# A vision block's first normalized tiles, turned in 32x32 blocks on VectorE and moved between partitions by transfers

## What was changed

The normalized tiles of an image are turned by VectorE in blocks of 32x32 into `block_turned`. In it each block is turned, but still stands in the partitions that it had. Sixteen transfers for each image, SBUF to SBUF, each of 32 partitions with 1 KB (32 KB), move the blocks to their partitions in `quad_turned`. The high and the low part are then read from there, one instruction for each half of the channels. Both buffers lie in space of `u` that later holds other data, so sets follow one another: the block turns of image b wait for the transfers of image b-1, and its transfers for the low parts of b-1. The splits of the first three images stand later in the lists of ScalarE and VectorE, the block turns stand where VectorE's split stood, and the split of the fourth stands in the loop of the second image's attention stage.

```diff
@@ sync
+            def spread_blocks(b):
+                sp.wait_ge(blocks_ready, CH * (b + 1))
+                if b >= 1:
+                    sp.wait_ge(xnlo_ready, CH * b)
+                for a in range(QUADS):
+                    for j in range(QUADS):
+                        sp.dma_start(
+                            quad_turned[j * QUAD:(j + 1) * QUAD, a, :, :, :].rearrange("p c t s -> p (c t s)"),
+                            block_turned[a * QUAD:(a + 1) * QUAD, j, :, :, :].rearrange("p c t s -> p (c t s)")
+                        ).then_inc(xt_in[b], 16)
...
-            for d in range(D):
+            for d in range(D - 1):
                 load_x(3, d)
+            spread_blocks(0)
+            load_x(3, D - 1)
             sp.wait_ge(qkvlo_ready, CH)
...
             sp.dma_start(chan_sb.rearrange("p v n -> p (v n)"), chan).then_inc(chan_in, 16)
+            for b in range(1, B):
+                spread_blocks(b)
@@ tensor
-            def xt(b):
-                for p in range(PAIRS):
-                    pe.wait_ge(xn_ready, TT * b + PAIR * (p + 1))
-                    ...
-                    turn(XT_BANKS[p], xn, p).then_inc(xt_done, 1)
...
                 tok_mix(b, 2)
-                xt(b - 1)
                 tok_mix(b, 3)
             dft_m()
             for j in range(TT):
                 qkv(0, j)
-            xt(B - 1)
@@ scalar
             def xn_split(b):
-                for p in range(PAIRS):
-                    act.wait_ge(xt_done, PAIRS * b + p + 1)
-                    copy(xn_hi[:, b, :, pair_cols(p)], turned(XT_BANKS[p]), xnhi_ready)
+                act.wait_ge(xt_in[b], 16 * XT_MOVES)
+                for c in range(CH):
+                    copy(in_quads(xn_hi, b, c), by_token(c), xnhi_ready)
...
             for b in range(B):
                 if b + 1 < B:
                     x_split(b + 1, 2)
-                if b >= 1:
-                    xn_split(b - 1)
                 h_out(b)
...
                     x_split(b + 2, 1)
+                if 1 <= b < B - 1:
+                    xn_split(b - 1)
...
-            xn_split(3)
+            xn_split(2)
             k_exp(0)
...
                 g_split(b - 1)
+                if b == 1:
+                    xn_split(3)
                 k_exp(b)
@@ vector
+            def turn_blocks(b):
+                dve.wait_ge(xn_ready, TT * (b + 1))
+                if b >= 1:
+                    dve.wait_ge(xt_in[b - 1], 16 * XT_MOVES)
+                for c in range(CH):
+                    nc.vector.transpose(block_turned[:, :, c, :, :].rearrange("p j t s -> p t j s"),
+                                        xn[:, :, c * P:(c + 1) * P].rearrange("p t (j s) -> p t j s", j=QUADS)
+                                        ).then_inc(blocks_ready, 1)
...
                 if b >= 1:
-                    xn_lo_split(b - 1)
+                    turn_blocks(b - 1)
                 stats1(b)
...
                 if b == 2:
                     uv_center(1)
+                if 1 <= b < B - 1:
+                    xn_lo_split(b - 1)
             proj_scale()
             c2_scale()
             m_join()
-            xn_lo_split(3)
+            xn_lo_split(2)
             m_lo_split()
+            turn_blocks(3)
             layernorm1(0)
             c2_lo_split()
             for b in range(1, B):
...
                 g_lo_split(b - 1)
+                if b == 1:
+                    xn_lo_split(3)
                 layernorm1(b)
```

More of the change, by code:

```diff
@@ L58 @@
 TOK_BANKS = (None, (6, 7), (0, 1), (2, 3))
-XT_BANKS = (4, 5)
 DFT_U_BANK, DFT_V_BANK, DFT_M_BANK = 6, 7, 4
@@ L76 @@
 HALF_LINE = 16
+QUAD = 32
+QUADS = P // QUAD
+XT_MOVES = QUADS * QUADS
 WARM_UP = 9
@@ L122, in build @@
         xn_lo = sb("xn_lo", [P, B, CH, T], F32R)
+        block_turned = u[:, B - 1, :, :].rearrange("p t n -> p (t n)").rearrange(
+            "p (j c t s) -> p j c t s", j=QUADS, c=CH, t=TT)
+        quad_turned = u[:, B - 2, :, :].rearrange("p t n -> p (t n)").rearrange(
+            "p (a c t s) -> p a c t s", a=QUADS, c=CH, t=TT)
         lead_w = u[:, B - 1, :, :].rearrange("p t n -> p (t n)")[:, 0:CH * C + C]
@@ L173, in pair_cols, with by_token, in_quads @@
             return slice(PAIR * p * P, PAIR * (p + 1) * P)
+        def by_token(c):
+            return quad_turned[:, :, c, :, :].rearrange("p a t s -> p t a s")
+        def in_quads(t, b, c):
+            return t[:, b, c, :].rearrange("p (t a s) -> p t a s", t=TT, a=QUADS)
         def pair(t, b, p):
@@ L215, in build @@
                              "m_raw", "m_ready", "mhi_ready", "mlo_ready"))
-        bn1_ready, mv1_ready, st1_ready, r1_ready, nm1_ready, xn_ready, xt_done, xnhi_ready, xnlo_ready = (
-            sem(n) for n in ("bn1_ready", "mv1_ready", "st1_ready", "r1_ready", "nm1_ready", "xn_ready", "xt_done",
-                             "xnhi_ready", "xnlo_ready"))
+        bn1_ready, mv1_ready, st1_ready, r1_ready, nm1_ready, xn_ready, blocks_ready, xnhi_ready, xnlo_ready = (
+            sem(n) for n in ("bn1_ready", "mv1_ready", "st1_ready", "r1_ready", "nm1_ready", "xn_ready",
+                             "blocks_ready", "xnhi_ready", "xnlo_ready"))
+        xt_in = [sem(f"xt_in{b}") for b in range(B)]
         qkv_done, ksq_ready, qsq_ready, k_ready, q_ready, v_ready = (
@@ L350, in turn @@
                 return mm
-            def xt(b):
-                for p in range(PAIRS):
-                    pe.wait_ge(xn_ready, TT * b + PAIR * (p + 1))
-                    if b >= 1:
-                        pe.wait_ge(xnlo_ready, PAIRS * (b - 1) + p + 1)
-                    if b == B - 1 and p == 0:
-                        pe.wait_ge(m_raw, 1)
-                    turn(XT_BANKS[p], xn, p).then_inc(xt_done, 1)
             def xt2(b):
@@ L399, in dft_m @@
                 pe.wait_ge(uv_ready, 2 * 2)
-                pe.wait_ge(xnlo_ready, PAIRS * (B - 2) + 1)
                 for m in range(CH):
@@ L413, in qkv @@
                 if j == 0:
-                    pe.wait_ge(xnlo_ready, PAIRS * (b + 1))
+                    pe.wait_ge(xnlo_ready, CH * (b + 1))
                 if n == 0:
@@ L481, in q_turn @@
                 if b == 0:
-                    pe.wait_ge(xnlo_ready, PAIRS * B)
+                    pe.wait_ge(m_raw, 1)
                 else:
@@ L695, in normalize1 @@
                     if b >= 1:
-                        act.wait_ge(xt_done, PAIRS * (b - 1) + t // PAIR + 1)
+                        act.wait_ge(blocks_ready, CH * b)
                     nc.scalar.activation(xn[:, t, :], h[:, b, t, :], ACT.Identity, bias=nm1[:, b, 0, t:t + 1],
@@ L1116, in xn_lo_split @@
             def xn_lo_split(b):
[L1117 to L1120, removed]
+                for c in range(CH):
+                    dve.wait_ge(xnhi_ready, CH * b + c + 1)
+                    nc.vector.tensor_tensor(in_quads(xn_lo, b, c), by_token(c), in_quads(xn_hi, b, c).bitcast(F32),
                                             ALU.subtract).then_inc(xnlo_ready, 1)
+            def turn_blocks(b):
+                dve.wait_ge(xn_ready, TT * (b + 1))
+                if b >= 1:
+                    dve.wait_ge(xt_in[b - 1], 16 * XT_MOVES)
+                for c in range(CH):
+                    nc.vector.transpose(block_turned[:, :, c, :, :].rearrange("p j t s -> p t j s"),
+                                        xn[:, :, c * P:(c + 1) * P].rearrange("p t (j s) -> p t j s", j=QUADS)
+                                        ).then_inc(blocks_ready, 1)
             def layernorm1(b):
```

## The computation

```python
# x (4, 512, 256, 4) float32
h = einsum('bhid,oi,od->bho', x, weighted_sum, weight)        # (4, 512, 256)
n = layernorm(h)
xn = rmsnorm(n) * scale1
q, k, v = xn @ qkv_w.T                                        # 16 heads of 16
q, k = exp(-0.5 q*q), exp(-0.5 k*k)
kv = einsum('bhnd,bhne->bhde', k, v)
out = q @ kv / (q . sum(k) + 1e-6)
x1 = n + gamma * (out @ proj_w.T + proj_b)
h1 = h + x1 + gamma * (gelu(rmsnorm(x1) * scale2 @ conv1_w.T + conv1_b) @ conv2_w.T + conv2_b)
result = h1 + real(ifft(fft(layernorm(h1)) @ w_freq)) + ffn_bias
```

## Where the time went without the edit

| | before |
|---|---|
| median time of 3 runs | 188.77 us (188.66 to 188.99) |
| the profiled execution's own time | 188.69 us |
| its span | 187.0 us |
| TensorE matmul busy | 181.5 us (97%) |
| VectorE busy | 141.4 us (76%) |
| ScalarE busy | 114.0 us (61%) |
| GpSimd busy | 32.8 us (18%) |
| transfers | 14.91 MB in 5200 packets |

### One profiled run, no edit

The page is one execution under the profiler, slowest core; times in us unless marked ns, Lnnn a source line. Parts: engine busy times, 40 slices in busy tenths (PEclk is TensorE's granted clock), DMA queues, the critical chain, the costliest instruction groups (busy, mean ns, idle before and its releaser), DMA issues.

```text
span 187.0 us, 3490 instructions
## 1 busy us (share of the span) xinstructions
PE 181.5 (97%) x1346; PEld 171.1 (92%) x1346; DVE 141.4 (76%) x278; ACT 114.0 (61%) x224; POOL 32.8 (18%) x36
## 2 busy tenths in 40 slices
PE   7799999999999999999999999999999999999994
PEld 7699998999999898989988999888998999999993
DVE  0479765969698555983981996999884995898994
ACT  4096649967472895672387378999796633622220
POOL 3344050140611200000002000201130200020571
DMA  5986869737200000000000000000000001101106
GB/s 186 342 307 230 307 225 390 257 123 245 96 0 4 0 0 0 4 0 0 0 4 0 0 0 4 4 0 0 4 0 0 4 0 56 56 4 51 61 5 224
DMA packets 5200, 14.91 MB, mean 80 GB/s; under 512 B 704, under 2 KB 960, under 8 KB 5184
## 3 DMA queue, kind: packets, MB, share of 16 engines
q1 hardware_dynamic: 5184, 14.69, 22.1%
HBM read 12.59 MB, written 2.10 MB: 79 GB/s over the span
## 4 chain that ended last, share of the span: by engine, by line
PE 81%; DMA 6%; DVE 5%; ACT 2%; POOL 1%; SPq 1%; issue 1%
PE ps L290 18%; PE ps L291 18%; PE ps L292 18%; PE ps L348 7%; PE ps L433 4%; PE ps L429 4%; PE ps L431 4%; DMA x_ring<-lead 4%; PE ps L455 4%; DMA x_ring<-x 2%; DVE xlo_ring L1055 2%; PE ps L494 2%; POOL r L966 1%; SPq L250 1%; PE ps L405 1%; ACT xhi_ring L659 1%
## 5 line engine op out<-in xcount | busy, mean ns | idle before, releaser
L659 ACT ACTIVATE xhi_ring<-x_ring 128x512 fp32r<-128x512 f32 (+1 forms) x36 | 27.2, 770 | 6.0 <-DMA x_ring<-lead 3.6
L290 PE MATMUL ps<-wtok_hi,xhi_ring 128*128 128x256 f32 x96 | 26.9, 281 | 0.0
L292 PE MATMUL ps<-wtok_lo,xhi_ring 128*128 128x256 f32 x96 | 26.7, 278 | 0.0
L291 PE MATMUL ps<-wtok_hi,xlo_ring 128*128 128x256 f32 x96 | 26.7, 278 | 0.0
L659 ACT ACTIVATE xn_hi<-ps 128x512 fp32r<-128x512 f32 x24 | 13.1, 594 | 11.7 <-PE ps L348 11.7
L796 ACT ACTIVATE x_ring<-ps,vecs 128x512 f32<-128x512 f32 x16 | 11.0, 685 | 14.2 <-PE ps L292 14.0
L290 PEld LDWEIGHTS ps<-wtok_hi,xhi_ring 128*128 128x128 f32 x96 | 18.0, 188 | 0.0
L292 PEld LDWEIGHTS ps<-wtok_lo,xhi_ring 128*128 128x128 f32 x96 | 18.0, 188 | 0.0
L291 PEld LDWEIGHTS ps<-wtok_hi,xlo_ring 128*128 128x128 f32 x96 | 18.0, 188 | 0.0
L290 PE MATMUL ps<-c_hi,xhi_ring 128*128 128x256 f32 x64 | 18.0, 281 | 0.0
L291 PE MATMUL ps<-c_hi,xlo_ring 128*128 128x256 f32 x64 | 17.8, 278 | 0.0
(11 more groups left out here) (144 smaller groups left out, 543.9 us busy)
## 6 DMA issues: line engine op xcount, KB each, us to landing
x_ring<-x SPq DMA_DIRECT2D x12, 512.0 KB, 4.2
out<-h SPq DMA_DIRECT2D x7, 256.0 KB, 2.0
x_ring<-lead SPq DMA_DIRECT2D x3, 512.0 KB, 7.5
wtok<-conv_w SPq DMA_DIRECT2D x2, 512.0 KB, 4.4
wtok<-qkv_w SPq DMA_DIRECT2D x1, 768.0 KB, 5.4
x_ring<-lead SPq DMA_DIRECT2D x2, 256.0 KB, 4.5
k<-lead SPq DMA_DIRECT2D x1, 512.0 KB, 5.4
x_ring<-chan SPq DMA_DIRECT2D x1, 512.0 KB, 3.7
```

The costliest lines, as they stand in the source:

```text
L290: nc.tensor.matmul(bank_ap, w_hi, m_hi_, start=first, stop=False)
L291: nc.tensor.matmul(bank_ap, w_lo, m_hi_, start=False, stop=False)
L292: return nc.tensor.matmul(bank_ap, w_hi, m_lo_, start=False, stop=last)
L659: nc.scalar.activation(dst, src, ACT.Copy).then_inc(done, 1)
```

## Expected

TensorE, busy without a gap, was taken to bound the kernel. About 4 us came off, but late centring and a late mask made the sum about 3.5 us lost: 192.3 us, range 187 to 197.

## On the chip

Slower: a run takes 7.4% more time than it did.

| | before | changed |
|---|---|---|
| median time | 188.88 us (188.66 to 189.1, 4 runs) | 202.82 us (202.4 to 203.62, 4 runs) |
| ratio to before | 1 | 1.0743, 95% interval 1.0703 to 1.0784 |
| span of the profiled execution | 187.0 us | 200.7 us |
| TensorE matmul busy | 181.5 us | 185.4 us |
| VectorE busy | 141.4 us | 145.7 us |

The account below looks back on a forecast made before the run.

Parts of the forecast that it names:

- TensorE's turns come off the path: Four sets of eight turns leave TensorE's chain, 3.5 us, plus a short wait in the first set: about 4 us removed.
- Block turns on VectorE: Two added block turns for each image on VectorE, estimated at 1.3 us per image from a neighbour with as many elements.
- A set of sixteen transfers takes 8 us: Each image's 16 transfers in one queue: about 6 us to issue at 0.37 us apart, some 2 us to land.
- What an 8 us set would have cost: ScalarE's third-image copy waits for transfers near 69 us; VectorE's work behind it puts the key-value mask near 77.5 us.
- The places of the loss: TensorE's product at 57.84 waits for centring until about 58 us; later TensorE waits nearly 3 us for the key-value mask.

## Review

### Why the prediction was wrong

It was forecast that the kernel gets slower, to 192.3 us with a range of 187 to 197; it took 202.82 us. The direction was right, the size was a quarter of the measured one.

- **TensorE's turns come off the path, 3.5 us and a short wait: right, and lost again as forecast.** All four sets are gone. With the transfers left out and all else of the change in place the kernel still took 190.0 us, ratio 1.0072, so VectorE's added work and order alone ate the gain.
- **Block turns on VectorE, 1.3 us for each image: right.** They took 1.30 us. They and their place cost about 1.5 us more than the turns on TensorE had given: without transfers the second key-value product started at 85.54 us, before at 84.01.
- **A set of sixteen transfers takes 8 us: this is the term that was mis-sized, and the step that failed.** It was worked out from two loads issued 0.37 us apart, 6 us for sixteen, and 2 us to land. The landing was about right, 1.8 us by the median and 1.8 to 2.8 us for the last of a set. But an issue of these transfers takes 0.59 us and the next comes after 0.63: 10.1 us for sixteen, 11.3 to 12.3 us for a set from the first issue to the last landing. The sets do not overlap, so four errors of 3.3 to 4.3 us, 15.7 us in all, stand one behind another in the chain; slack took part of them, and the kernel came out 10.5 us above the forecast. The 0.37 us was also the distance behind an issue of 0.33 us; the second of the same two loads took 0.44 us, and at the start of the kernel before six loads went out 0.43 to 0.48 us apart. With 0.47 us sixteen issues come to 7.5 us, nearer but still short; no row of the kernel before shows a transfer of this kind. That sixteen issues in a row make a set too long is the main cause of the measured outcome: with the same bytes in eight transfers, all else the same, the kernel took 190.27 us, with four 189.84, with sixteen 202.82.
- **What an 8 us set would have cost was probably too high.** With eight issues a set took about 6.4 us, and the kernel 190.3 us, no more than with no transfers at all. The forecast's chain had ScalarE's copies of the third image wait for a set of 8 us, and the mask at 77.5 us; with eight issues the copy did not wait, at 66.7 us, and the mask started at 74.3 us (75.5 with four issues, whose profiled execution ran about 1.1 us later by then). The third set began at 59.3 us in the former; with 8 us it would have landed at 67.3, 0.7 us behind the copy's start, which by estimate puts the mask near 75. No run had a set of 8 us. So a set of 6.4 us is free here, and the 5 to 6 us that sixteen issues add to each of four sets cost 12.5 us of the kernel; where between the two lengths the cost begins was not measured.
- **The places of the loss: right for the first, not for the second.** The forecast was that TensorE waits for the centring, until about 58 us, and later for the mask. It waited 4.6 us for the centring, which ended at 60.6 us. At the mask, where nearly 3 us were forecast, it waited 1.0; in place of this it waited 2.3 and 1.9 us for the key exponentials, which stand in ScalarE's order behind its copy of the moved tiles.
- **The clock: not in the sum.** Idle stretches of 4.6, 2.3 and 1.9 us each had a stretch at the lower level behind them. Ahead of the last this cost little or nothing: the transfers' chain set when TensorE could go on, and with products of a constant tile put in, which held the clock at 1.00 throughout, the exponentials behind the last set were ready at 96.2 us, in the changed kernel at 95.8. What counted is behind the last: from the second key-value product to the end the changed kernel needed 104.8 us, the kernel before 103.0. The 13.7 us between the spans are thus 11.85 us by which that product started later (1.5 of them also without transfers) and 1.85 us behind it. With the added products that last stretch was back at about 103.0 us, while the median was 202.93 us, and 202.25 with fewer of them, since they themselves delayed the product by 1.8 and 1.3 us.

The Trainium skill, in DMA: Bandwidth & Descriptors, Rules for kernel authors, advises to coalesce many small transfers and says that under 64 KB one mostly pays overhead. The trace agrees for 32 KB, and shows where the overhead lies: the 1.8 us to land overlap for all but the last of a set, the 0.63 us between issues do not. By the section Anatomy of one DMA of the same page of the Trainium skill a transfer issued by GpSimd has a fixed part of about 2.0 us; the 1.8 us here, of another issuing engine, come near it.

### What to carry to other kernels

When work is moved to transfers, cost a set by the number of its issues in one queue, with the issue time of that very kind and of issues in a row, and multiply by the sets that depend on one another; the bytes of each may not matter, as they did not here from 32 to 128 KB. A set whose length is below the slack of its consumers is free, and beyond it the excess of each set can delay the next, so a term that is repeated along a chain needs the most careful reading. And an engine that has been the bottleneck for the whole span can become slower by its own clock once something makes it wait, but here only the slow stretch behind the last such wait was clearly paid.

### What the runs showed of the hardware

- An issue of these SBUF-to-SBUF transfers took 0.59 us (median of 64) whether it moved 32 KB in 32 partitions, 64 KB in 32 partitions or, at 0.60 us, 128 KB in 128 partitions. Loads from HBM, 256 to 768 KB, took 0.33 to 0.44 us of issue where the queue had stood idle or held few others. A load of 512 KB right behind the sixteen issues of the first set took 0.58 us, the same load half a microsecond behind four of them 0.33. Why issues in such a row cost more is open; a set issued from two queues was not tried.
- VectorE's block turn of 128x512 float32 elements, read and written with strides, took 0.69 us, as much as its subtraction of the same size (0.69).
- Nearly equal waits ended in different clocks: with the transfers left out TensorE stood idle for 2.6 us ahead of the transform's product, the clock stayed at 1.00 and the product took 2.05 us; with four transfers it stood idle for 2.5 us, the clock fell to 0.50, and the product took 3.00 us:

```profile
58.03 2.05 PE L423 MATMUL ps<-k,v 128*128 128x128 f32 x16 [2.59 <-DVE v L1183]
```

```profile
58.07 3.00 PE L425 MATMUL ps<-k,v 128*128 128x128 f32 x16 [2.55 <-DVE v L1185]
```

The first is the timeline of TensorE without transfers, the second with four. The two kernels' medians differ by 0.2 us all the same, 190.00 and 189.84. Nor does the difference belong to the kernels: over ten executions each, the mean granted clock lay between 0.982 and 1.000 without transfers and between 0.990 and 1.000 with four.
